# Ten places instead of six for reloading the activations of gate and up beside the output projection, on eight cores

**Trace summary.** The page is one execution under the profiler, slowest core; times in us unless marked ns, Lnnn a source line. Parts: engine busy times, 40 slices in busy tenths (PEclk is TensorE's granted clock), DMA queues, the critical chain, the costliest instruction groups (busy, mean ns, idle before and its releaser), DMA issues.

```text
span 2539.7 us, 50986 instructions; the slowest of 8 cores (2512.9 to 2539.7 us)
## 1 busy us (share of the span) xinstructions
PE 2417.8 (95%) x14180; PEld 1209.6 (48%) x14180; DVE 1545.5 (61%) x2197; ACT 1288.6 (51%) x2263; POOL 447.5 (18%) x807
## 2 busy tenths in 40 slices
PE   5999889999999999999999689999999998899999
PEld 2555334445555555555555334444444444444444
DVE  5766034456777777777655557777766636565554
ACT  1444344445555555555555646666666644433332
POOL 0000000003333333333333411111111100011110
PEclk8999999999999999999999899999999999999999
DMA  8888888874444444334322788888887788777764
GB/s 215 258 240 227 194 224 225 233 213 147 117 123 120 126 124 127 123 118 128 100 59 74 251 275 283 270 269 274 272 264 262 216 232 223 216 230 236 220 202 146
DMA packets 182085, 498.82 MB, mean 196 GB/s; under 512 B 18880, under 2 KB 60224, under 8 KB 175936
## 3 DMA queue, kind: packets, MB, share of 16 engines
q1 hardware_dynamic: 108624, 263.54, 33.1%
q0 software_dynamic: 41904, 162.55, 22.1%
q10 hardware_dynamic: 31296, 69.48, 9.8%
HBM read 451.18 MB, written 61.08 MB: 202 GB/s over the span
## 4 chain that ended last, share of the span: by engine, by line
PE 79%; DMA 12%; DVE 4%; ACT 3%; issue 2%; ACTq 0%; DVEq 0%; POOL 0%; SPq 0%; POOLq 0%
PE j_ps L727 16%; PE d_ps L885 12%; PE gps L834 12%; PE ups L844 12%; DMA wfp<-gwt_r 9%; PE v_ps L697 8%; PE s_ps L752 5%; PE o_ps L774 5%; PE j_ps L730 4%; PE wops L860 3%; ACT wfp L1330 1%; DMA hgr<-hgscr 1%; DMA xf<-xfull 1%; PE tp_ps L669 1%; DMA wfx<-dwt_r 1%
## 5 line engine op out<-in xcount | busy, mean ns | idle before, releaser
L1395 ACT ACTIVATE s<-s_ps,rk 128x512 bf16<-128x512 f32 (+3 forms) x768 | 438.7, 580 | 292.5 <-PE s_ps L752 259.0
L727 PE MATMUL j_ps<-xnT,wkf 128*128 128x512 bf16 x2048 | 557.3, 379 | 5.8 <-DVE oT L1072 2.5
L697 PE MATMUL v_ps<-wvb,xnT 128*128 128x512 bf16 x2048 | 465.9, 389 | 25.8 <-ACT vst L1313 12.6
L615 POOL TENSOR_TENSOR s<-s,maskb 128x128 bf16<-128x128 bf16 x512 | 291.7, 573 | 625.7 <-ACT s L1395 607.8
L697 PEld LDWEIGHTS v_ps<-wvb,xnT 128*128 128x128 bf16 x2048 | 202.3, 100 | 272.2 <-issue 50.3
L834 PE MATMUL gps<-terng,xqT 128*128 128x512 bf16 x1408 | 322.8, 383 | 7.8 <-ACT silu L1410 7.5
L844 PE MATMUL ups<-ternu,xqT 128*128 128x512 bf16 x1408 | 318.3, 379 | 0.0
L885 PE MATMUL d_ps<-dtern,hqT 128*128 128x512 bf16 x1408 | 304.1, 379 | 2.0 <-DVE hqT L1255 2.0
L752 PE MATMUL s_ps<-qT,kT 128*128 128x512 bf16 (+3 forms) x768 | 250.4, 326 | 16.8 <-ACT rk L1389 9.7
L727 PEld LDWEIGHTS j_ps<-xnT,wkf 128*128 128x128 bf16 x2048 | 195.2, 98 | 148.5 <-issue 7.1
L774 PE MATMUL o_ps<-vt,s 128*128 128x129 bf16 x2304 | 254.2, 220 | 3.6 <-POOL s L615 2.5
(11 more groups left out here) (127 smaller groups left out, 2525.5 us busy)
## 6 DMA issues: line engine op xcount, KB each, us to landing
wfp<-gwt_r POOLq DMA_DIRECT2D x176, 512.0 KB, 6.4
wfp<-gwt_r ACTq DMA_DIRECT2D x100, 512.0 KB, 6.1
wfx<-dwt_r SPq DMA_DIRECT2D x88, 512.0 KB, 5.5
wfp<-dwt_r POOLq DMA_DIRECT2D x88, 512.0 KB, 5.6
wfp<-gwt_r SPq DMA_DIRECT2D x76, 512.0 KB, 4.2
xf<-xfull SPq DMA_DIRECT2D x32, 1024.0 KB, 7.4
hgscr<-hgb SPq DMA_DIRECT2D x88, 256.0 KB, 5.3
hgr<-hgscr SPq DMA_DIRECT2D x88, 256.0 KB, 4.2
```

Of the source, the lines that this page charges most:

```text
L615: at["mask", u] = pool.did(po.tensor_tensor(s2[u % NS2][:, 0:128], s2[u % NS2][:, 0:128], maskb[:, slot * 128:(slot + 1) * 128], ALU.mult))
L697: ins = te.matmul(v_ps[i % 4][:], xv[:, j, f, s * 128:(s + 1) * 128], wvb[m % 2][:, f * 512:(f + 1) * 512], start=(f == 0), stop=(f == 15))
L727: ins = te.matmul(j_ps[c % 2][:], wkf[h % 2][:, f * 128:(f + 1) * 128], xv[:, j, f, :], start=(f == 0), stop=(f == 15))
L1395: at["s_read", x] = did(sc.activation(s2[u % NS2][:, 0:w], s_ps[x % 3][:, 0:w], ACT.Square, scale=rk[:, c + slot:c + slot + 1]))
```

**Timings so far.**

- time, 2 runs: 2538.82 and 2724.68 us (median 2631.75)
- profiled execution: 2541.64 us; span 2539.7 us (core 0, the slowest), the others 2512.9 to 2530.6 us
- TensorE busy: 2417.8 us, 95% of the span
- VectorE, ScalarE, GpSimd busy: 61%, 51%, 18%
- granted clock of TensorE, mean: 0.982 (core 0)
- DMA, mean over the span: 196 GB/s
- chain that ended last: PE 79%; DMA 12%; of it `hgr<-hgscr` 1%
- `hgr<-hgscr`: 88 loads of 256 KB, median 4.2 us to landing

**Reference program.**

```python
def activation_quant(x):
    scale = 127.0 / jnp.clip(jnp.max(jnp.abs(x), axis=-1, keepdims=True), 1e-05, None)
    return jnp.clip(jnp.round(x * scale), -128, 127) / scale

def bit_linear(x, w, g):
    xn = rms_norm(x, g)
    xq = ste(xn, activation_quant(xn))
    wq = ste(w, weight_quant(w))          # weights become -1, 0, 1 times a scale
    return xq @ wq.T

def ffn(x, gate_w, down_w, gate_norm_w, down_norm_w):
    y = bit_linear(x, gate_w, gate_norm_w)
    gate, up = jnp.split(y, 2, axis=-1)
    h = gate * jax.nn.sigmoid(gate) * up  # [rows, 5632]
    return bit_linear(h, down_w, down_norm_w)

# attention: ... ; return o @ Wo.T
x = x + attention(layernorm(x)) + ffn(layernorm(x))
```

**Change tried.** Four more places are laid out behind `hqb`, on the right side of the memory, where the results of the weight comparisons (`sgn`) lie; the buffer that only kept that region free shrinks from 16 KB to 8 KB of each partition. Chunks 0 to 69 rotate through ten places, chunks 70 to 87 through the first six. Ten loads are issued at the start instead of six, and each later one when the chunk before it in its place has been read. The first weight comparisons of the down projection (iterations 28 and 30), which write where the four new places lie, wait until chunk 69 has been read.

```diff
-    s_hgr = [sem(f"s_hgr{i}") for i in range(6)]
+    s_hgr = [sem(f"s_hgr{i}") for i in range(10)]
...
     hgr = [sb(f"hgr{i}", 512, F32, es_h, "right") for i in range(6)]
     hqb = [sb(f"hqb{i}", 512, BF16, es_h, "right") for i in range(4)]
-    keep.append(sb("keep1", 16 * 256, F32, es_h, "right"))
+    hgr += [sb(f"hgr{i}", 512, F32, es_h, "right") for i in range(6, 10)]
+    keep.append(sb("keep1", 8 * 256, F32, es_h, "right"))
...
+    CH_TEN = 70
+    PLACE = {c: c % 10 if c < CH_TEN else (c - CH_TEN) % 6 for c in range(NCH)}
+    BEFORE = {c: max((b for b in range(c) if PLACE[b] == PLACE[c]), default=None) for c in range(NCH)}
+    NEXT = {b: c for c, b in BEFORE.items() if b is not None}
...
         def load_h(c):
             jc, s = divmod(c, NOWN)
-            if c >= 6:
-                sp.wait_ge(dve.h, at["hq", c - 6])
-            at["hgr", c] = s_hgr[c % 6].did(sp.dma_start(
-                out=hgr[c % 6][:], in_=hgscr[s][:, jc * 512:(jc + 1) * 512]), 16)
+            if BEFORE[c] is not None:
+                sp.wait_ge(dve.h, at["hq", BEFORE[c]])
+            at["hgr", c] = s_hgr[PLACE[c]].did(sp.dma_start(
+                out=hgr[PLACE[c]][:], in_=hgscr[s][:, jc * 512:(jc + 1) * 512]), 16)
...
-        for c in range(6):
+        for c in range(10):
             load_h(c)
         for it in range(4 * NOWN):
             if it:
                 store_a(it - 1)
             for c in CH_AT[it + 1]:
-                if c + 6 < NCH:
-                    load_h(c + 6)
+                if c in NEXT:
+                    load_h(NEXT[c])
...
-                at["hq", c] = did(v.tensor_single_scalar(hqb[c % 4][:], hgr[c % 6][:], CR, ALU.subtract))
+                at["hq", c] = did(v.tensor_single_scalar(hqb[c % 4][:], hgr[PLACE[c]][:], CR, ALU.subtract))
...
-                sc.wait_ge(s_hgr[c % 6].h, at["hgr", c])
-                at["h8", c] = did(sc.activation(hgr[c % 6][:], hgr[c % 6][:], ACT.Identity,
+                sc.wait_ge(s_hgr[PLACE[c]].h, at["hgr", c])
+                at["h8", c] = did(sc.activation(hgr[PLACE[c]][:], hgr[PLACE[c]][:], ACT.Identity,
                                                 scale=qsh[:, s:s + 1], bias=CR))
...
             if it in (4 * NOWN - 4, 4 * NOWN - 2):
+                sc.wait_ge(dve.h, at["hq", CH_TEN - 1])
                 signs(2 * NPAIRS + it - (4 * NOWN - 4), 1)
```

**Outcome.** New time over old: 0.9956, so close to no change.

The kernel after takes 2524.2 us (median of 41 runs) where the kernel before takes 2537.4 us (median of 40). The ratio is 0.9956, with a 95% interval of 0.9942 to 0.9970: about 11 us faster (7.6 to 14.7), clear of noise and well within 2%. The predicted time was 2526 us. In some executions of either kernel the cores of one die run at a lower granted clock and the time is longer; the medians are of all runs, the ratio of those without it.

What follows compares the result with a forecast made beforehand. TensorE was taken to bound the kernel. Shorter stalls (11 us) and less-slowed matmuls behind them (2 us) summed to 13 us against an undisturbed 2538.8 us, predicting 2526 us, range 2514 to 2541 us.

Steps and rivals of the forecast that it cites:

- The forecast gain: Output projection: 11 us from shorter stalls plus 2 us from matmuls less slowed after them, 13 us in all.
- Where the kernel waits: Output projection: TensorE's two stalls, 7.68 and 8.14 us, come from the reload nearly starved during the 16.1 us weight loads.
- What four places cover: Output projection: four places at 1.4 us a chunk cover 5.5 us per burst, cutting the stalls from 15.8 to 4.8 us.
- Are the places full when the burst begins?: Between bursts: DMA engines busy 0.73 of the time at 207 GB/s leave room to refill four 256 KB chunks in 21 us.
- The clock: Matmuls of the iteration after each stall: 5.03 and 5.63 us instead of 3.62, 3.4 us together; say 2 us spared.
- The way in which it could fail: Reloads delay projected-tile stores in the same queue, blocking engines that feed TensorE; one added 8 us stall gives about 2547 us.
- What costs nothing: Iterations 28 and 30: the added wait is for a chunk used at iteration 25, so it costs nothing.
- DMA engines busy all the time: Weight loads in the output projection: DMA engines always busy for 16.1 us, the reload nearly starved.
- ceiling: Output projection: the most the change could gain, about 19 us, 0.8% of the kernel.

**Why the prediction was right.**

**The outcome and its main cause.** The kernel became 11 us faster (ratio 0.9956) because four more reload places let TensorE run one more iteration of the output projection (4.1 us) into each of two weight loads, during which the reload is starved. TensorE stopped 12.05 us after a weight load was issued with six places and 16.2 us after it with ten; it resumed 17.8 to 20.6 us after it either way. The stalls fell from 15.3 to 5.6 us in all (mean of eight cores), and the stage from 153.9 to 142.2 us. That it is the overlap with these loads was shown by moving the loads alone: with six places and the same bytes, in quarters two iterations apart, the stage took 139.5 us and the kernel 0.9932 of its time before. And with ten places up to chunk 40 and six from there, between the two loads, the first stall stayed short (3.3 us) and the second was long again (6.6 us). The forecast gain was 13 us; the kernel gained 11 (7.6 to 14.7), the stage 11.7.

**Where the kernel waits.** The prediction read two stalls of 7.68 and 8.14 us from TensorE's timeline, and put both down to the reload being nearly starved while 2 MB of projection weights land. The place and the cause were right. That each stall falls into the 16.1 us in which the weights land was not exact: on the slowest core TensorE stopped some 4 us before they had landed and resumed 3.8 us after.

**What four places cover.** It took a chunk's 1.4 us for each place, 5.5 us a stall. Measured: 4.7 and 5.0 us. This term was somewhat too large, and its form was wrong: that it came near is in part luck. TensorE passes whole iterations of three chunks, so the stop moves in steps of 4.1 us: eight places moved it, at 14 of 16 loads, nearly as far as ten (16.0 us after the issue), and brought 8.3 of the 11.7 us in the stage. The rest of the cover, 0.6 to 0.9 us a stall, is an earlier resumption. Had the prediction counted iterations, it would have said 4.1 us a stall and 8.2 in all, where 9.8 were measured.

**Are the places full when the burst begins?** It argued from DMA engines busy 0.73 of the time between the bursts that they would be. They were: eight chunks were read after the issue on every core, at both bursts, against four with six places.

**The clock.** It expected 2 of the 3.4 us back that the slower matmuls behind the stalls cost. Beyond the 3.62 us that an iteration's matmuls take at the full clock, those behind the two stalls of a core took 3.5 us before and 2.0 after (sums of both stalls, means of eight cores), so 1.5 came back. They were slower behind all 16 stalls before and behind 10 of 16 after: on the slowest core the iteration behind a wait of 3.17 us took 6.01 us (granted clock 0.61), the one behind a wait of 2.08 us took 3.62, that is 226 ns a matmul, as in stretches with a granted clock of 1.00, the 2.4 GHz level. On another core a wait of 2.68 us was followed by 3.62 and one of 2.25 us by 5.09, so the length of the wait alone doesn't decide it.

**The way in which it could fail.** More reloads in flight were to hold up the stores in the same queue, and with them the engines that feed TensorE. The trace after shows four waits of ScalarE for a store on the eight cores, 0.3 to 1.0 us each, where there were none before; the price named was 8 us. Nor do the rows bear out the mechanism: stores issued during the first weight load took 13.9 and 15.3 us to land with six places already. That they came to be waited for because TensorE now gets one iteration further is likely, and not shown.

**What costs nothing.** The added wait at iterations 28 and 30 shows nowhere on TensorE: after the second stall it has no wait over 0.3 us until the 1.97 us at the first down matmul, which are there before as well. The down projection takes 308.1 us before and 308.5 after.

**What the prediction left out: why the reload starves.** It took "DMA engines busy all the time" for the reason. Busy they are, but the split is the point: in 13 us of a weight load the queue of the weights had 86.2% of the engines' time and the reload's 8.9%, though a reload issued in that time waited 14.6 us to land. In 8 us in the middle of that load the two queues moved 82 and 81 packets, 1.34 and 0.17 MB. With the weights in smaller packets (3.7 KB), issued at once, they moved 492 and 488 packets in 13 us. So they took turns packet by packet, and the one with the longer packets had the larger share: there one of the weights held an engine 0.34 us, one of the reload 0.09 us. Beside packets of 15 KB, 1.36 us each, the reload got 0.37 MB, beside those of 3.7 KB 0.77 MB. The Trainium skill, page "DMA: Bandwidth & Descriptors", section "Queues, rings and completion order", says that an engine goes round the queues that have work and changes only at the end of a packet; the equal counts agree with that, taking the profile's packets for the page's. Its section "Issuing engines are not separate DMA queues" says that transfers interleave on the same 16 engines whoever issued them; here that holds, and the two issuers did not get equal shares.

Small packets and pauses each help: with six places the stage took 153.9 us with whole loads, 146.4 with small packets in one burst, 142.3 with large packets and pauses, and 139.5 with both; with ten places, small packets and pauses it took 136.3 us. The runs don't separate how much of the remainder in each is latency and how much is bandwidth.

**What to carry to other kernels.**

When a stream through a few buffers stalls a busy engine, look at what else loads at that moment before adding buffers: splitting two 2 MB loads into quarters two iterations apart gained more in the stage (14.4 us) with six buffers than four more buffers did (11.7 us), and cost no memory; over the whole kernel the two are too close to tell apart (ratios 0.9932 and 0.9956). Count how far extra buffers carry the consumer in its whole steps, here three chunks and 4.1 us, and not by the buffer. And a gain in a stage of a few stalls has a ceiling that can be read before: the stalls plus the slower matmuls behind them, here 19 us in 2540.

**What the runs showed of the hardware.**

Two queues with work on both took turns by packets and not by bytes: 82 against 81 packets in 8 us, with 91.5% and 6.8% of the engines' time, and with smaller packets on one of them 492 against 488 in 13 us, with 80.7% and 21.4%. A load that writes 16 KB to each partition as bf16 went in 144 packets of 14.6 KB on average (2.10 MB), the same load in four column quarters in 576 packets of 3.6 KB. Beside the large packets a reload of 2 KB rows into SBUF fell to 28 GB/s at most (0.37 MB in 13 us), where it needs 191. Stores in the same queue as the reloads took 13.9 and 15.3 us to land there, against a median of about 4 us over the stage.
